# Two transfers of layer 1, the maxima into the stack and the block outputs into memory, issued by SyncE instead of ScalarE

## The diff under test

Both issues leave ScalarE's program and stand in SyncE's, with the wait for ScalarE's copy that each had. The maxima's transfer keeps its step of the list; the store of a pair stands in the step of its copy, before the load of a later pair that may fall in the same step. In SyncE's list both come ahead of the loads, stacks, strips and rows of the same step. The semaphores, their counts, the sizes and the addresses are the same.

```diff
@@ SyncE's program
+                def stack_max(k):
+
+                    s, g = divmod(k, 4)
+                    wait_moved(sp, ("mx", k))
+                    sp.dma_start(stack[STACK:STACK + 3, 0, 4 * g:4 * (g + 1), :].rearrange("n h (q c) -> n (h q) c", c=P),
+                                  max_rows[:, max_group(k) % 2, :]).then_inc(max_stacked[g], 16)
+
+                def store_block(n):
+                    g, first = BLOCK_PAIRS[n][0], 2 * P * PAIR_IN_GROUP[n]
+                    sp.wait_ge(block_y_moved, n + 1)
+                    sp.dma_start(placed_dram[g][first:first + 2 * P, :].rearrange("(k p) c -> p k c", p=P),
+                                  y_b[:, n % 2]).then_inc(block_y_stored[n % 2], 16)
...
                     if m == TABLE_AT:
                         store_table()
+                    for k in group_at(m, (m + 1, GROUP + MX_AT + 2)):
+                        stack_max(k)
+                    for n in pairs_at(m, "copy"):
+                        store_block(n)
                     for n, at in LOADS.items():
                         if at == m:
                             load_block_pair(n)
@@ ScalarE's program
-                def stack_max(k):
-
-                    s, g = divmod(k, 4)
-                    wait_moved(act, ("mx", k))
-                    act.dma_start(stack[STACK:STACK + 3, 0, 4 * g:4 * (g + 1), :].rearrange("n h (q c) -> n (h q) c", c=P),
-                                  max_rows[:, max_group(k) % 2, :]).then_inc(max_stacked[g], 16)
...
                     nc.scalar.copy(y_b[:, n % 2], ps[:, SIDE2, 2 * P:4 * P].rearrange("p (i c) -> p i c", i=2)).then_inc(block_y_moved, 1)
-                    g, first = BLOCK_PAIRS[n][0], 2 * P * PAIR_IN_GROUP[n]
-                    act.wait_ge(block_y_moved, n + 1)
-                    act.dma_start(placed_dram[g][first:first + 2 * P, :].rearrange("(k p) c -> p k c", p=P),
-                                  y_b[:, n % 2]).then_inc(block_y_stored[n % 2], 16)
...
                     for what in turned_at(m - 1):
                         evacuate(*what)
-                    for k in group_at(m, (m + 1, GROUP + MX_AT + 2)):
-                        stack_max(k)
```

## The program it belongs to

```python
# layer 1, first attention: full rows, with a relative bias
scores = einsum('bhqd,bhkd->bhqk', q, k) * scale + bias[None]
attn = einsum('bhqk,bhkd->bhqd', softmax(scores), v)
# layer 1, second attention: causal
scores = where(causal, einsum("bqhd,bkhd->bhqk", q, k) / sqrt(hd), -1e9)
a = softmax(scores, axis=-1)
out = einsum("bhqk,bkhd->bqhd", a, v).reshape(B, S, D) @ Wo
# layer 1, experts: the two best of eight for each token
gates = softmax(top_v)
hid = silu(einsum('td,edh->teh', t, w1))
out = einsum('te,ted->td', combine, einsum('teh,ehd->ted', hid, w2))
```

## Where the time went without the edit

| | before |
|---|---|
| median of 3 runs, lowest to highest | 1944.83 us, 1940.11 to 1947.4 |
| profiled execution: its own time, and its span | 1943.29 us, 1941.6 us |
| granted TensorE clock, mean of the span | 0.918 |
| PE busy | 1683.3 us (87%) |
| DVE busy | 1366.5 us (70%) |
| ACT busy | 992.5 us (51%) |
| POOL busy | 730.8 us (38%) |
| transfers issued by ScalarE (queue q10) | 18864 packets, 10.10 MB |
| transfers issued by SyncE (queue q1) | 111360 packets, 149.34 MB |

### Its profile

How to read it: one execution, slowest core, us unless ns; L and a number is a source line. 1 busy time by engine, 2 the same in 40 slices (tenths; PEclk the granted TensorE clock), 3 DMA queues, 4 the chain that set the end, 5 groups by cost and what they waited for, 6 DMA issues and landing times. The chain is left out here.

```text
span 1941.6 us, 50562 instructions
## 1 busy us (share of the span) xinstructions
PE 1683.3 (87%) x19203; PEld 1169.1 (60%) x19203; DVE 1366.5 (70%) x4296; ACT 992.5 (51%) x2066; POOL 730.8 (38%) x974
## 2 busy tenths in 40 slices
PE   3889889899939469989989999899999979989787
PEld 2667767677726347645746646656666736656355
DVE  6677877787721257876877877867867877875656
ACT  2554555555512136646647647557557546546442
POOL 3110221111134147624635636615625666610310
PEclk7999999999969779988969969989999979989899
DMA  4621122211018143432132222252252222256121
GB/s 115 185 79 56 44 64 81 72 51 39 8 34 263 51 133 113 145 118 76 60 113 78 83 88 70 82 164 81 77 169 80 76 85 81 78 146 187 48 56 51
DMA packets 136542, 178.52 MB, mean 92 GB/s; under 512 B 21536, under 2 KB 107744, under 8 KB 135024
## 3 DMA queue, kind: packets, MB, share of 16 engines
q1 hardware_dynamic: 111360, 149.34, 25.2%
q0 software_dynamic: 6080, 15.86, 2.6%
q10 hardware_dynamic: 18864, 10.10, 1.8%
HBM read 126.92 MB, written 50.17 MB: 91 GB/s over the span
## 5 line engine op out<-in xcount | busy, mean ns | idle before, releaser
L1986 POOL TENSOR_SCALAR l_XY<-l_XY,l_nmax 128x512 f32<-128x512 f32 x512 | 391.3, 771 | 230.3 <-DVE l_nmax L2596 220.8
L2260 PE MATMUL ps<-l_stack 72*128 72x512 bf16 (+3 forms) x1024 | 369.7, 369 | 80.1 <-DVE l_nmax L2596 65.4
L2596 DVE CUSTOM_DVE_ANT_0 l_XY<-ps,strips 128x512 f32<-128x512 f32 x512 | 341.5, 687 | 126.6 <-PE ps L2260 122.5
L2079 ACT ACTIVATE PT<-ps 128x512 f32<-128x512 f32 x512 | 304.8, 598 | 196.5 <-PE ps L2279 184.3
L2279 PE MATMUL ps<-ident,l_XY 128*128 128x128 f32 x2048 | 317.9, 278 | 1.8 <-POOL l_XY L1986 1.0
L2596 DVE CUSTOM_DVE_ANT_0 ps<-ps,mask 128x384 f32<-128x384 f32 (+3 forms) x512 | 244.2, 510 | 96.5 <-PE ps L2260 95.1
L2279 PEld LDWEIGHTS ps<-ident,l_XY 128*128 128x128 f32 x2048 | 240.6, 142 | 82.3 <-issue 23.4
L2260 PEld LDWEIGHTS ps<-l_stack 72*128 72x128 bf16 x1024 | 105.4, 104 | 178.1 <-DVE l_nmax L2596 102.2
L2289 PE MATMUL ps<-l_stack 75*128 75x256 bf16 (+3 forms) x512 | 168.4, 330 | 14.0 <-DMA l_stack<-max_rows 5.8
L2087 ACT ACTIVATE PT_even<-ps 128x512 f32<-128x512 f32 (+1 forms) x256 | 120.6, 493 | 51.7 <-PE ps L2291 42.8
L2318 PE MATMUL ps<-PT,v_aug 128*10 128x128 f32 x4096 | 138.4, 277 | 0.0
(11 more groups left out here) (382 smaller groups left out, 3178.7 us busy)
## 6 DMA issues: line engine op xcount, KB each, us to landing
l_stack<-parts_dram SPq DMA_DIRECT2D x384, 96.0 KB
stack<-parts_dram SPq DMA_DIRECT2D x48, 384.0 KB
strips<-bias_dram SPq DMA_DIRECT2D x8, 1792.0 KB, 6.9
parts_dram<-l_parts SPq DMA_DIRECT2D x32, 384.0 KB, 2.7
rows_dram<-mask SPq DMA_DIRECT2D x6, 2048.0 KB, 9.2
w_b<-table_dram SPq DMA_DIRECT2D x48, 256.0 KB, 3.0
parts_dram<-parts SPq DMA_DIRECT2D x16, 384.0 KB, 7.0
strips<-bias_dram POOLq DMA_DIRECT2D x12, 448.0 KB, 9.2
```

Source lines behind the costliest of these rows:

```text
L1986: nc.gpsimd.tensor_scalar(XY[:, c % XY_BUFS], XY[:, c % XY_BUFS], -1.0, nmax[:, c % 8:c % 8 + 1], ALU.mult, ALU.add).then_inc(y_pool, 1)
L2079: nc.scalar.activation(PT[:, quad(u), j], src.rearrange("p (k q) -> p k q", q=P), ACT.Exp).then_inc(moved, 1)
L2260: nc.tensor.matmul(ps[:, n % 3, 0:w], stack[0:STACK, 0, h, q * P:(q + 1) * P], stack[0:STACK, 1, h, 0:w], start=True, stop=True).then_inc( ...
L2596: nc.vector.tensor_tensor_reduce(out=dst, in0=src, in1=add, scale=-1.0, scalar=3.0e38, op0=ALU.add, op1=ALU.min, accum_out=low).then_inc(s ...
```

## A guess before measuring

TensorE was taken to set the pace in the causal slots, with ScalarE mostly waiting for it. The terms -7 - 3 + 5 = -5 us on 1944.8 gave about 1940 us, range 1927 to 1952.

## Measured

| | before | after |
|---|---|---|
| median | 1943.73 us (23 runs) | 1954.39 us (23 runs) |
| lowest to highest | 1935.45 to 1951.19 us | 1947.16 to 1964.57 us |
| profiled execution: span | 1941.6 us | 1958.9 us |
| granted TensorE clock | 0.918 | 0.917 |
| PE busy | 1683.3 us | 1685.9 us |

A forecast was written before the change was run, and what follows sets the result against it.

The forecast's parts named there:

- ScalarE spared: Causal slots: a fifth of the 36.4 us of issues and pauses taken off ScalarE reaches the end, -7 us.
- maxima issued sooner: SyncE issues the maxima once copied, where ScalarE came one or two us later; 3 us of TensorE's waits won.
- SyncE's list: In-order SyncE issues maxima late behind loads of pairs, and single loads or transfers cost some tenths elsewhere; +5 us in all.
- the backlog of loads at the head of a group of pairs: At the head of each of two groups of pairs, loads ahead in SyncE make maxima about 1 to 3 us late.
- overlapping parts of one stall: TensorE's waits for the maxima transfer, 5.8 us, and its weight loads' waits, 7.3 us, overlap; 3 us counted as won.
- The rival in the prediction: Pair windows: maxima land behind 640 KB of loads, TensorE idles 1.5 us at some 16 of 32 groups; about 1958 us.

## Afterwards

### Why the prediction was wrong

The prediction was 1940 us, from -7 us (ScalarE spared), -3 us (maxima issued sooner) and +5 us (SyncE's list); measured was a loss of 0.63%, some 12 us. The main cause of the measured outcome: in the three stretches with pairs of expert blocks, SyncE issues the maxima of the causal attention up to 12 us behind their copy, as its in-order list holds a wait for a landing, the loads and stores of pairs and other transfers into the stack ahead of them, and TensorE, which needs them for the next matmul of its own list, stands still. Its waits for these 12 KB transfers rose from 5.8 to 25.6 us. With the 12 transfers of those stretches left on ScalarE and all else moved the kernel took 0.9983 of the time before, for 1.0063.

- **The step that failed: the cost of SyncE's list, put at 5 us.** It was read from one place, the backlog of loads at the head of a group of pairs, at 1 to 3 us each, with some tenths elsewhere. That place stalled TensorE by 1.84 and 1.03 us, as said. The large stalls, 5.85, 6.47 and 7.80 us, came later in each stretch, and made TensorE's waits for this transfer in the three stretches 24.7 us, for 0.7 before. Between the copy of the maxima and their issue SyncE's list held, in the first stretch, 4.3 us of a wait for a landing, a store and a load; in the middle one the last 2 us of that wait, two stores and two loads; in the third the end of a load, six transfers into the stack (4.3 us), a store and a load, all pushed back by 3.5 us of the same wait. With only that order changed, the wait put later and a load put behind the maxima, the kernel went from 1.0063 to 0.9944 of the time before: 1.2%, some 23 us, where 5 were counted. The waits agree: 25.6 us less 3.0 us is 22.6 us. So do the profiled stretches, which grew by 27.1 us with the change and by 3.1 us with the better order; a part of their growth is TensorE's lower clock there (0.89 to 0.91 for 0.94 to 0.98). The shift of the loads was not tried on the kernel before, so a part of the 23 us could be a gain of its own.
- **What could have been read.** The list of SyncE in the kernel before showed it. In the first two stretches its two stores of the parts were followed by a gap of 4.8 and 6.6 us and then by loads, right across the copies of the second maxima at 1288.03 and 1432.66. In the third, six transfers into the stack (4.2 us) began at 1756.46 and a load followed them, when ScalarE copied the third maxima at 1756.84. A wait in a list costs nothing while the transfers behind it have time to spare, and these loads had nine steps; the maxima have five from copy to use.
- **The gain on ScalarE.** 7 us from issues and pauses and 3 us from sooner maxima, 10 us in all, were counted. The kernel with all 64 transfers on SyncE and a better order came out 0.56% faster (interval 0.31 to 0.81%), some 11 us. The sum agrees, but that is in part luck, as the terms don't. The sooner maxima were worth more than 3 us: outside the three stretches TensorE had waited 5.2 us for this transfer, and in that kernel it waited none, and from the first maxima to the first pairs, where little but the maxima's 12 transfers had moved, its profiled execution took 412.1 us for 419.5. How much of the rest comes from the issues that ScalarE is spared, how much from the clock and how much from the order of the loads, no run tells. The prediction also took the matmuls' wait for the maxima, 5.8 us, and the weight loads' wait, 7.3 us in 9 times, for overlapping parts of one stall. They are not: the second stayed 7.3 us when the first went to 25.6. The stores alone brought nothing (1.0015, interval 0.9996 to 1.0034), so the pauses that they spare ScalarE were not what TensorE waited for, or were paid back by late loads of weights (5.6 us of waits for 0.9).
- **The rival in the prediction** gave 1958 us, near the 1954 measured, but by another way, so the nearness is luck: each maxima transfer lands late behind the loads in the shared queue, 1.5 us in some 16 groups. The waits were 8, three of them 20.1 of 25.6 us, and the transfer of the middle one took 2.73 us from issue. With the same bytes in the same queue and only the list reordered the loss was gone. The Trainium skill, "DMA: Bandwidth & Descriptors", section "Issuing engines are not separate DMA queues", says that transfers issued by different engines run on the same 16 DMA engines and that only issue time is saved by spreading them, time which is usually small beside the transfer. The runs fit the first half: 4.6 MB went from ScalarE's queue to SyncE's, and with the list reordered that cost nothing. The second half holds here for a single issue, 0.77 us (the median) for a maxima transfer that took 2.73 us. What cost the time was the rest of the list ahead of that issue: the load of a pair alone held it for 3.3 us or more, and the wait for a landing for 3.5 to 4.4 us.
- **Splitting the loss.** With the maxima alone on SyncE the ratio was 1.0048 and the waits 13.9 us; with the stores alone 1.0015. Together they are worse in the stalls than either (25.6 us), as the stores lengthen the list ahead of the maxima: these were issued 9.8, 10.9 and 11.75 us behind their copies at the three large stalls, for 7.2, 8.1 and 8.0 us with the maxima alone. Whether SyncE's waits for ScalarE's output copies have a part in that is not shown. With the wait for the landing put later alone the ratio was 1.0032, with the load behind the maxima alone 1.0003. The Trainium skill, "DMA: Bandwidth & Descriptors", section "Rules for kernel authors", asks for a wait on the completion of a transfer before another reads its bytes. That wait stayed in every run, so no run shows what happens without it; moving it from behind the store to ahead of the reader changed the ratio from 1.0063 to 1.0032.

### What to carry to other kernels

Before a transfer moves to another engine's list, lay the time at which its data are ready, and the time at which its reader wants them, beside what that list does in between, at every kind of place where it occurs and not only where a backlog is plain; here, at one of the three large stalls, 2 us of a landing and 9 us of stores and loads stood ahead of a transfer of 2.7 us, where before its reader came 6 to 8 us after the copy. In an in-order list the most urgent transfer goes first, and a wait for a landing belongs to the transfer that reads, not behind the one that wrote. A loss after such a move is no proof against the move: with the list reordered the kernel was 0.56% faster than before it.

### What the runs showed of the hardware

A pair's load took SyncE 3.3 to 3.6 us, though its four issues last 0.33 us each (the median): ahead of each block's two transfers stand two reads of the plan into registers, 0.27 us each by the median and up to 0.70 us, and short gaps around them. And an issue on ScalarE did not stop the activation under way. In the timeline of the kernel before (the engine's and the issue's rows) both run together, which fits that taking 36 us of issues and pauses off ScalarE brought at most 11 us:

```profile
1270.85 0.60 ACT L2136 ACTIVATE l_qk<-ps 128x512 f32<-128x512 f32 x1 [1.77 <-PE ps L2368]
1270.86 0.76 ACTq L2149 DMA_DIRECT2D l_stack<-max_rows  x1
```
